# The tail of an attention and mixture kernel: last accumulator in two column halves, scales by another route, gate tiles between hidden matmuls

## The diff under test

The copy of the last accumulator, the denominators, their inverses, the projection, the addition and the statistics are done in two chunks of 256 columns, in banks of their own. The first image's scales go to DRAM and come back repeated over 96 rows. The second image's scales are spread by matmuls that take the scale column, repeated, as weights and the identity as moving data. Its gate's eight tiles stand two by two behind the first four hidden matmuls. The count stands ahead of the last share, and the last two stores move to ScalarE's queue.

```diff
-TAIL = ((None, 1, 0, 0), (SLOTS, 1, 0, 1), (SLOTS + 0.5, 1, 0, 0), (SLOTS + 1, 0, 2, 1), (SLOTS + 2, 3, 0, 1),
-        (SLOTS + 4, 0, 0, 0))
+CHUNKS = 2
+CHUNK = HALF // CHUNKS
...
+            def spread_scale():
+
+                sp.wait_ge(scale_ready, 1)
+                sp.dma_start(scale_dram[0].rearrange("(t p) -> p t", p=P), scale[:, 0], allow_slow_non_contiguous=True).then_inc(
+                    scale_out, 16)
+                sp.wait_ge(scale_out, 16)
+                for half in range(HALVES):
+                    cols = slice(half * HALF, (half + 1) * HALF)
+                    sp.dma_start(scale_c[:, 0, cols], scale_dram[0:1, cols].broadcast_to([C, HALF])).then_inc(
+                        scale_in[half], 16)
...
+                def den_(c):
+
+                    pe.wait_ge(acc_out, LAST + 1 + c)
+                    for q in range(CHUNK_QT * c, CHUNK_QT * (c + 1)):
+                        mm = pe.matmul(ps[:, CHUNK_BANKS[c], q * NH:(q + 1) * NH], acc_sb[1][:, q * P:(q + 1) * P],
                                        spread_sb[:, 0:P:LW], start=True, stop=True)
-                    mm.then_inc(misc_ready, 1)
...
+                    mm.then_inc(chunk_mm[c], 1)
...
+                def last_proj(c):
+
+                    pe.wait_ge(chunk_out[c], 2)
+                    cols = slice(c * CHUNK, (c + 1) * CHUNK)
+                    pe.matmul(ps[0:C, CHUNK_BANKS[c], cols], wp_sb[:], on[1][:, cols],
+                              start=True, stop=True).then_inc(chunk_mm[c], 1)
...
+                def spread(half):
+
+                    pe.wait_ge(scale_ready, OWN)
+                    pe.wait_ge(hid_out, BLK * HALVES - ROT + half + 1)
...
+                        t = half * QT + q
+                        mm = pe.matmul(ps[0:C, SPREAD_BANKS[half], q * P:(q + 1) * P],
+                                       scale[:, OWN - 1, t:t + 1].broadcast_to([P, C]), identity[:], start=True, stop=True)
+                    mm.then_inc(spread_mm, 1)
...
+                for c in range(CHUNKS):
+                    den_(c)
+                mix_first((0,))
+                for c in range(CHUNKS):
+                    inverse_den(c)
+                for c in range(CHUNKS):
+                    last_proj(c)
+                mix_first((1, 2))
+                do_jobs(SLOTS + 2)
+                mix_first((3, 4, 5))
+                keep_warm(1, SC + 2)
                 if mixing:
 
                     for i in range(BLK * HALVES):
                         half, blk = divmod(i, BLK)
-                        if i < HALVES:
-                            pe.wait_ge(first_spread_out, i + 1)
+                        pe.wait_ge(h_xn, HALVES * (OWN - 1) + half + 1)
+                        if i < CHUNKS:
+                            pe.wait_ge(chunk_out[i], 3)
                         wait(pe, hid_out, i - ROT + 1)
                         pe.matmul(ps[:, SC + i % ROT, :], w1_sb[:, blk * P:(blk + 1) * P],
                                   xn[:, 1, half * HALF:(half + 1) * HALF], start=True, stop=True).then_inc(hid_ready, 1)
-                    do_jobs(SLOTS + 5)
-                    for blk, slot in enumerate((SLOTS + 6, COUNT, SLOTS + 7)):
+                        if i < QT:
+                            gate_tiles(OWN - 1, range(HALVES * i, HALVES * (i + 1)))
+                    for blk in range(BLK):
                         mix(BLK * HALVES + blk)
-                        do_jobs(slot)
-
+                    for half in range(HALVES):
+                        spread(half)
                     for i, cols in enumerate(LAST_SHARES):
                         for blk in range(BLK):
                             mix(BLK * (2 * HALVES - 1) + blk, cols, i)
+                        if i == 0:
+                            do_jobs(COUNT)
...
-                        nc.scalar.copy(acc_sb[hh % HALVES][:], ps[:, ACC, :]).then_inc(acc_out, 1)
+                    for cols in (slice(0, HALF),) if hh < LAST else [slice(c * CHUNK, (c + 1) * CHUNK) for c in range(CHUNKS)]:
+                        nc.scalar.copy(acc_sb[hh % HALVES][:, cols], ps[:, ACC, cols]).then_inc(acc_out, 1)
...
                     for i in range(BLK * HALVES):
-                        if i == BLK:
-                            weight_exp(1)
+                        if i == QT:
+                            gate_exp(1)
                         relu(i)
-                    for slot in range(SLOTS + 5, SLOTS + 8):
-                        do_jobs(slot)
+                    weight_exp(1)
+                    for half in range(HALVES):
+                        spread(half)
...
+            for i, cols in enumerate(LAST_SHARES):
+                if i == len(LAST_SHARES) - 1:
+                    act.wait_ge(flags_ready, 1)
+                    done = act.value_load(complete[0:1, 0:1], min_val=0, max_val=1)
+                act.wait_ge(res_ready[OWN - 1], 2 + i)
+                to = slice(HALF + cols.start, HALF + cols.stop)
+                nc.scalar.dma_start(out[OWN - 1, :, to], res[:, OWN - 1, to]).then_inc(stored_last, 16)
...
+                for c in range(CHUNKS):
+                    last_den(c)
+                for c in range(CHUNKS):
+                    last_on(c)
+                for c in range(CHUNKS):
+                    last_add(c)
+                for c in range(CHUNKS):
+                    dve.wait_ge(chunk_out[c], 3)
+                    chunk_stats(HALVES - 1, c)
+                last_gather()
+                do_jobs(SLOTS + 2)
                 for half in range(HALVES):
                     normalise(3, half).then_inc(h_xn, 1)
...
                 gate_flags(1)
-                do_jobs(COUNT)
+                if not mixing:
+                    do_jobs(COUNT)
                 if mixing:
+                    finish(1, 0)
+                    finish(1, 1, LAST_SHARES[0], 0)
+                    do_jobs(COUNT)
                     step(nc.vector.tensor_copy(flags[:], raised[:]))
                     step(nc.vector.tensor_reduce(least[:], flags[:], AX.X, ALU.min))
                     nc.vector.tensor_copy(complete[:], least[:]).then_inc(flags_ready, 1)
-                    finish(1, 0)
-                    for i, cols in enumerate(LAST_SHARES):
-                        finish(1, 1, cols, i)
+                    finish(1, 1, LAST_SHARES[1], 1)
```

More of the change, by code:

```diff
@@ L133 @@
 TURN = HIDDEN_SLOTS[-1] + 1
-COUNT = SLOTS + 6.5
-TAIL = ((None, 1, 0, 0), (SLOTS, 1, 0, 1), (SLOTS + 0.5, 1, 0, 0), (SLOTS + 1, 0, 2, 1), (SLOTS + 2, 3, 0, 1),
-        (SLOTS + 4, 0, 0, 0))
+COUNT = SLOTS + 6
+CHUNKS = 2
+CHUNK = HALF // CHUNKS
+CHUNK_QT = QT // CHUNKS
+CHUNK_BANKS = (SC, SC + 1)
+LAST = OWN * HALVES - 1
+SPREAD_BANKS = (SC, SC + 1)
 LAST_SHARES = (slice(0, HALF // 2), slice(HALF // 2, HALF))
@@ L174, in misc_jobs @@
             put(slot, "hidden", i)
[L175 to L178, removed]
     put(SLOTS + 2, "mean", OWN + 1)
     put(SLOTS + 4, "gate", 1)
[L181 to L184, removed]
     put(COUNT, "count")
@@ L290, in attention_mixture_kernel @@
         spread_sb = sb("spread_sb", [P, P])
-        one_row_sb = sb("one_row_sb", [KT, KT, C])
         ones = sb("ones", [P, P])
@@ L299, in attention_mixture_kernel @@
         unit_rows = sb("unit_rows", [P, 1])
+        last_stats = sb("last_stats", [C, HALVES * CHUNKS, 6])
+        last_placed = sb("last_placed", [C, GRP, HALVES * CHUNKS * 6])
         mv = sb("mv", [C, ROUNDS, 2])
@@ L334, in attention_mixture_kernel @@
         r_dram = nc.dram_tensor("r_scratch", (HALVES, NH, HALF), F32).ap()
+        scale_dram = nc.dram_tensor("scale_scratch", (1, N), F32).ap()
         queue = nc.dram_tensor("queue", (OTHERS, C, N), F32).ap()
@@ L373, in attention_mixture_kernel @@
         den_ready, on_ready = sem("den_ready"), sem("on_ready")
-        first_spread, first_spread_out = sem("first_spread"), sem("first_spread_out")
+        spread_mm, spread_out = sem("spread_mm"), sem("spread_out")
+        chunk_mm = [sem(f"chunk_mm{c}") for c in range(CHUNKS)]
+        chunk_out = [sem(f"chunk_out{c}") for c in range(CHUNKS)]
+        scale_out = fixed("scale_out")
+        scale_in = [fixed(f"scale_in{i}") for i in range(HALVES)]
         h_xn, e_in, e_out = sem("h_xn"), sem("e_in"), sem("e_out")
@@ L382, in attention_mixture_kernel @@
         WEIGHTS = ((wv_sb, wv), (identity, ident), (wp_sb, wp), (gw_sb, gw), (w1_sb, w1), (b1_sb, b1), (w2_sb, w2),
-                   (b2_sb, b2), (spread_sb, spread_den), (one_row_sb, one_row))
+                   (b2_sb, b2), (spread_sb, spread_den))
         W_ALL = 16 * (len(WEIGHTS) + 1)
@@ L562, in _, with store @@
             run_pass()
-            def store(b, i, cols, done):
+            def store(b, i):
+                cols = slice(i * HALF, (i + 1) * HALF)
                 sp.wait_ge(res_ready[b], i + 1)
-                sp.dma_start(out[b, :, cols], res[:, b, cols]).then_inc(done, 16)
-            def store_last(done):
-                store(OWN - 1, 0, slice(0, HALF), done)
```

(143 more changed lines are left out.)

4 lines of the change are left out of this document (removed).

## What the kernel has to compute

```python
x = x + _L0_conv_ref(_gn(x), w_qkv, w_proj, b_proj)          # x: (16, 96, 32, 32) float32, 8 heads of 12
x = x + _L1_conv_ref(_gn(x), gate_w, gate_b, w1, b1, w2, b2)

# _L1_conv_ref, cut
scores = softmax(x_flat @ gate_w + gate_b, -1)
top_v, top_i = top_k(scores, 2)
top_w = softmax(top_v, -1)
wmap = top_w.T.reshape(K, b, h, w)
present = (top_i[:, :, None] == arange(4)[None, None, :]).any(0)   # over all pixels of all images
coef = einsum('ke,kbhw->ebhw', present, wmap)
hdn = relu(einsum('bchw,edc->ebdhw', x, w1) + b1)
y = einsum('ebdhw,eod->ebohw', hdn, w2) + b2
out = einsum('ebohw,ebhw->bohw', y, coef)
```

## Baseline

| what | value |
|---|---|
| median of 3 runs | 264.39 us (263.8 to 265.19) |
| profiled execution, its own time | 264.88 us |
| its span, slowest core (core 1) | 263.1 us, cores 258.7 to 263.1 |
| granted TensorE clock, core 1 | 0.963 over the span, 1.00 from 231.5 to 258 us |
| busy: PE, DVE, ACT, POOL | 94%, 72%, 62%, 19% of the span |
| busy from 250 to 258 us (8.00 us) | PE 7.97, DVE 5.14, ACT 1.75 |
| mixture result, 96x512: L1349, then L1353 | 0.75 and 0.69 us |
| the same, 96x256 | 0.48 and 0.42 us |
| hidden matmuls of the tail, L941 x12 | 5.33 us in the chain |
| count to outcome, L1358 to L1451 | 253.34 to 254.09 us |
| scales of the first image, L1338 | written at 218.7 us |

### Its profile

How to read it: one execution, slowest core, us unless ns; L and a number is a source line. 1 busy time by engine, 2 the same in 40 slices (tenths; PEclk the granted TensorE clock), 3 DMA queues, 4 the chain that set the end, 5 groups by cost and what they waited for, 6 DMA issues and landing times.

```text
span 263.1 us, 3793 instructions; the slowest of 8 cores (258.7 to 263.1 us)
## 1 busy us (share of the span) xinstructions
PE 247.0 (94%) x1308; PEld 90.2 (34%) x1308; DVE 190.2 (72%) x407; ACT 163.7 (62%) x334; POOL 50.5 (19%) x66
## 2 busy tenths in 40 slices
PE   5999459999999999999999999999999999999992
PEld 1344213333433333323333323233334333246551
DVE  3559447988887898879999887999893243536762
ACT  2399223877777776767778666777876666812520
POOL 6081029907700100400020040002003100000300
PEclk9799957999999999999999999999999799999998
DMA  6434555402481251100000010000001000000102
GB/s 148 86 48 84 137 145 140 120 24 63 122 209 60 78 172 29 43 2 2 0 2 5 3 42 0 2 0 3 4 2 43 4 0 0 0 2 0 60 2 71
DMA packets 8795, 12.88 MB, mean 49 GB/s; under 512 B 3696, under 2 KB 5712, under 8 KB 8408
## 3 DMA queue, kind: packets, MB, share of 16 engines
q1 hardware_dynamic: 8336, 12.43, 18.0%
q10 hardware_dynamic: 432, 0.12, 0.2%
HBM read 8.72 MB, written 3.00 MB: 45 GB/s over the span
## 4 chain that ended last, share of the span: by engine, by line
PE 82%; DVE 5%; SPq 5%; DMA 4%; issue 2%; ACT 0%; ACTq 0%; DVEq 0%
PE ps L876 22%; PE ps L852 20%; PE ps L837 20%; PE ps L793 4%; DVE hm L1404 3%; SPq L423 2%; PE ps L759 2%; DMA Ks<-k_first_scratch 2%; PE ps L941 2%; DMA place<-in_ident 2%; PE ps L712 2%; PE ps L654 2%; PE ps L726 2%; PE ps L770 2%; PE ps L752 1%
## 5 line engine op out<-in xcount | busy, mean ns | idle before, releaser
L1121 ACT ACTIVATE probs<-ps 128x512 f32<-128x512 f32 x256 | 131.2, 610 | 45.1 <-PE ps L837 44.9
L1404 DVE TENSOR_REDUCE hm<-ps 128x1 f32<-128x512 f32 x224 | 137.6, 681 | 26.4 <-PE ps L852 26.0
L852 PE MATMUL ps<-Ks,Qs 108*128 108x512 bf16 x224 | 86.1, 390 | 7.1 <-issue 6.3
L837 PE MATMUL ps<-Qs,Ks 111*128 111x512 bf16 x256 | 92.7, 384 | 0.0
L876 PE MATMUL ps<-probs,V 128*32 128x512 f32 x512 | 62.6, 604 | 0.0
L852 PEld LDWEIGHTS ps<-Ks,Qs 108*128 108x128 bf16 x224 | 21.8, 98 | 60.0 <-DVE hm L1404 32.5
L837 PEld LDWEIGHTS ps<-Qs,Ks 111*128 111x128 bf16 x256 | 25.1, 98 | 33.0 <-ACT probs L1121 13.5
L1521 POOL TENSOR_TENSOR mparts<-mts,ones 16x128 bf16<-16x128 f32 x16 | 6.2, 389 | 144.8 <-ACT mts L1030 144.1
L876 PEld LDWEIGHTS ps<-probs,V 128*32 128x32 f32 x512 | 13.3, 110 | 30.4 <-ACT probs L1121 15.7
L1254 DVE CUSTOM_DVE_ANT_0 probs<-ps,probs 128x512 f32<-128x512 f32 x16 | 10.2, 688 | 3.8 <-ACT probs L1076 2.3
L684 PE MATMUL ps<-Qs 32*128 32x512 f32 x32 | 11.5, 634 | 0.0
(11 more groups left out here) (127 smaller groups left out, 181.1 us busy)
## 6 DMA issues: line engine op xcount, KB each, us to landing
Qs<-q_scratch SPq DMA_DIRECT2D x18, 144.0 KB
Ks<-k_scratch SPq DMA_DIRECT2D x6, 288.0 KB
Ks<-k_first_scratch SPq DMA_DIRECT2D x4, 288.0 KB
Qs<-q_first_scratch SPq DMA_DIRECT2D x6, 144.0 KB
q_scratch<-parts_all SPq DMA_DIRECT2D x3, 288.0 KB, 7.8
X<-in_x SPq DMA_DIRECT2D x4, 192.0 KB, 4.7
den<-r_scratch SPq DMA_DIRECT2D x3, 256.0 KB
Ks<-parts_all SPq DMA_DIRECT2D x8, 72.0 KB
```

Source lines behind the costliest of these rows:

```text
L837: mm = pe.matmul(ps[:, bank, n * queries:(n + 1) * queries], Ks[0:ROWS, b, g, j, kt * P:(kt + 1) * P], Qs[0:ROWS, b, half, g, j, tile * P: ...
L852: pe.matmul(ps[:, bank_of("search", m), :], Qs[0:PAIRS, b, half, g, h, qt * P:(qt + 1) * P], Ks[0:PAIRS, b, g, h, kh * HALF:(kh + 1) * HAL ...
L1121: nc.scalar.activation(probs[:, a % PROB_BUFS, j, :], ps[:, SCORE_BANKS[HG * a + j], :], ACT.Exp, scale=SCALE).then_inc(exp_done, 1)
L1404: nc.vector.tensor_reduce(hm[u % 2][:, h, qt, kh:kh + 1], ps[:, bank_of("search", n), :], AX.X, ALU.max).then_inc(max_done, 1)
```

## Timing with the edit

The edit cost 1.7% of the run time.

The changed kernel takes 269.28 us in the median against 264.39 us before: ratio 1.0174, 95% interval 1.0132 to 1.0216. One of its four runs (295.29 us) was a slow one, in which cores 4 to 7 were granted a TensorE clock of 0.82 to 0.84, and the ratio is of the other three, 268.69 to 269.69 us. By the median of these three, 268.88 us, the loss is 4.5 us, where 263.3 us had been forecast.

What follows compares the result with a forecast made beforehand. TensorE's queue was taken to set the tail before, VectorE after the change, ending near 258.0 us against 258.94; with 0.2 us from the loop, 1.1 us less gives 263.3 us, range 261.9 to 264.8.

Steps and rivals of the forecast that it cites:

- its store and reloads have over 15 us of slack: First image's scales through DRAM: ready long before needed, so removing their spreading from TensorE saves 1.91 us there.
- The way to slower that was feared: End of tail: ScalarE's outcome read and other engines' branches, if over 2 us, give 265.8 us; slower by over 0.5%: 0.11.
- The sum for the tail: Accumulator copy to last result: TensorE relieved, links halved, gate later, VectorE last; end near 258.0 against 258.94 us.
- From the copy's start to the end of the gathering: Tail's start: column halves overlap copy, matmul and VectorE work, bringing the gathering 1.3 us earlier.
- From the copy to the finished scales: Middle of the tail: gate spread between hidden matmuls, so scales are ready near 250.3 us, against 249.1.
- the stretch from the gate's result to the scales: After the gate: 4.5 us falls to 3.6, as a 0.93 us subtraction no longer overlaps GpSimd's addition.
- From the scales to the last result: Tail's end on VectorE: flags 3.5 us, finishing 1.44, 0.90 and 0.90, count and reduction 0.85; 7.6 us together.
- The bound did move to VectorE: Tail: TensorE's queue set it before; after the change VectorE does, and TensorE has slack at the end.

## Afterwards

### Why the prediction was wrong

**The main cause.** The kernel is some 4.5 us slower (268.88 us against 264.39, ratio 1.0174) because each core writes its first image's scales to DRAM as 1,024 pieces of 4 bytes that lie side by side there. That store took 10.3 to 20.6 us to land, and within 20 us of its issue ScalarE or VectorE of each core stood still once in the tail, for 0.8 to 4.4 us, with its inputs ready. With the same store cut into 128 pieces of 32 bytes, and nothing else changed, it landed in 1.4 us and the kernel took 263.18 us, 0.9911 of the kernel before (0.9885 to 0.9938); with the store as it is, the ratio was 1.0174. The store alone, added to the kernel before and read by nobody, gave holes on five of eight cores in the trace; its four runs, 264.39 to 269.2 us, scatter too much to price it.

**The step that failed: "its store and reloads have over 15 us of slack".** This was said of the new way of the first image's scales, to DRAM and back. The scales are indeed ready at 218.7 us in the kernel before and wanted only after 242 us. The step asked when the data is needed, and charged nothing for what the transfer does to others. On the slowest core the accumulator copy waited 5.68 us instead of 1.30, a hole of 4.4 us. TensorE, idle for 4.87 us behind it, was then granted 0.56 of full speed from 234 to 240 us: from the copy to the first hidden matmul took 12.0 us (234.06 to 246.07), against 9.1 us (232.52 to 241.62) with the store in 32-byte pieces, so 2.9 us more. From there to the last result both took the same 16.5 us. The two losses, 7.3 us, account for that core: 266.9 less 7.3 is 259.6 us.

**The way to slower that was feared did not come.** It was, at a price of over 2 us, that the flags are ready late and ScalarE must read the outcome ahead of the last store. From last result to end of span took 4.2 us before and 4.35 us after, so this cost 0.2 us at most.

**The sum for the tail was right in kind, some 0.7 us short.** The sum took the first image's scale spreading off TensorE, halved the steps from the accumulator's copy to the group norm's gathering, put the gate between hidden matmuls and ended the tail on VectorE. It can be checked where the store is harmless, on a core of the kernel with 32-byte pieces. From the copy's start to the end of the gathering: 6.0 us instead of 7.45, 1.4 us gained where 1.3 was estimated. From the copy to the finished scales: 18.2 us instead of 17.4, 0.9 us later where 1.2 was estimated, because the gate lies between hidden matmuls; its subtraction indeed fell from 1.12 to 0.19 us once no addition of GpSimd ran beside it. The sum put the stretch from the gate's result to the scales at 4.5 us before the change, where the trace has 4.7 (244.39 to 249.10), and at 3.6 us after, where it took 3.8. From the scales to the last result: 7.35 us where 7.6 was estimated, as the count and its reduction held VectorE for 0.6 us and not 0.85. Copy to last result: 25.6 us instead of 27.2. That is 1.6 us less where 0.9 was forecast. The remainder of the 2.3 us gained (0.9% of 264.4) lies outside this stretch and wasn't traced further. That this kernel's 263.18 us stands so near the forecast of 263.3 is chance: the gain was 2.3 us where 1.1 was forecast, against a kernel before that ran at 265.07 us beside it.

**The bound did move to VectorE.** In the changed kernel the chain that ended last leaves TensorE at the gate's result and stays on VectorE, but for two short ScalarE exponentials, to the last addition. Before, it stayed on TensorE until 258 us.

**What the good part of the change is.** With the first image's scales spread by matmuls on TensorE, and chunks, gate placement and count as in the change, the kernel took 264.97 us, 1.0024 of before (0.9992 to 1.0057): no gain. Copy to last result was 27.25 us there, 1.66 us more than with DRAM in 32-byte pieces, near the 1.91 us that the matmuls occupy TensorE. What the chunks gain, that arrangement gives back; taking the spreading off TensorE is what brings the kernel below 264.4 us, and the way in which it was done is what costs some 6 us.

**What stays open.** Why an engine that waits for nothing in DRAM stands still is not shown. The trace names no releaser for the longest holes. Some traffic of the engines themselves that passes through DRAM would fit, as the hole falls on different instructions on different cores. One piece of evidence is in the traces. The profile has DMA queues of the kind "instruction", and one packet of 0.02 MB on them falls into this stretch of the tail. In the kernel before with the store alone added it took 3.3 to 3.9 us on the five cores that stalled and 2.2 to 2.6 us on the three that didn't, against 0.9 to 1.4 us in the kernel before. The DMA view of 231 to 238 us gives packets, MB and packet time as a share of 16 engines over these 7 us. A stalled core with the store (core 4):

```profile
q8 instruction: 1, 0.02, 3.4%
```

A core with the store that did not stall (core 0):

```profile
q8 instruction: 1, 0.02, 2.1%
```

Core 4 of the kernel before:

```profile
q8 instruction: 1, 0.02, 0.8%
```

So traffic of that kind was slow there too, and slowest where an engine stalled. That the engines waited for it is not shown: in the changed kernel the packet starts only after the hole, on all eight cores.

Whether one core's store holds up its neighbours wasn't tried either. The traces point that way: with the store alone, three of the five stalled cores had their own store landed after 10.1 to 10.4 us and stood still 3 to 9 us later, with no transfer of their own but that packet under way.

### What to carry to other kernels

A DMA that "has slack" still has to be checked for how it lays its pieces in DRAM: let each write cover at least a run of neighbouring elements, or choose the DRAM layout that makes the store contiguous and leave the reordering to the load, which took the same 4-byte pattern in 2.1 to 2.7 us (one read of 4 KB; a load that also repeats the data over 96 rows in such pieces wasn't tried). When a store's landing time is many times that of another of the same bytes, look for idle time of unrelated engines in the 20 us behind its issue, also after it has landed, and add half-clock TensorE time behind it. Measure such a transfer alone, added unread to the old kernel, before crediting the change with what it frees.

### What the runs showed of the hardware

- 4 KB written from 128 partitions to DRAM took, from issue to landing, 1.4 us as 128 contiguous pieces of 32 bytes, 2.5 to 3.8 us as 1,024 pieces of 4 bytes at distances of 512 bytes, and 10.1 to 20.6 us as 1,024 pieces of 4 bytes side by side. 1,024 pieces of 4 bytes read took 2.1 to 2.7 us.
- The DMA engines were done with the slow store long before it landed: on one core it was issued at 216.91 us, their share was 0.16 from 217 to 220 us and 0.00 from 220 to 234 us, and it landed at 236.4 us.
- The Trainium skill, page "DMA: Bandwidth & Descriptors", section "Specifications", says that below 512 bytes a transfer is done as a read-modify-write. By that rule all three stores would be treated alike; their 1.4, 2.5 and 19.5 us differ by more than a factor of ten, so here being under 512 bytes doesn't decide, and between the two stores of 4-byte pieces the layout does. No run here shows a store of pieces of 512 bytes or more in this place.
- Loads behind such a store suffer too: on three cores, where the store landed first, the two repeated loads of 192 KB took 10.5 to 12.7 us, against 2.8 to 3.1 us on all cores once the store was in 32-byte pieces.
- Within 20 us of the store's issue, ScalarE or VectorE of the changed kernel stood still for 0.8 to 4.4 us beyond the usual wait, once on each core, at an instruction that differed from core to core. On two of them, cores 0 and 2, their own store had landed some 6 us before. With the store alone in the kernel before, five of eight cores stalled.
- 4.87 us without work on TensorE were followed by a granted clock of 0.50 from 236 to 241 us, the lower of its levels. The eight matmul instructions of the denominators, first behind the gap, took 1.72 us instead of 1.06.
